# The near sum of a graph network: one-hot rows as weights and a folding matmul, or messages as weights in strips of 32 features

## What was changed

The messages of a tile become the weights, in four strips of 32 features at the four column positions, and the tile's one-hot rows (32 columns) stream against each strip. The result is features by nodes at once, and the four tiles add up in PSUM. That makes 16 float32 matmuls with 32 weight columns and 32 streamed columns for a near unit, where there were 4 with 32 weight columns and 128 streamed. ScalarE's copy, the folding matmul, their buffers and semaphores go, and VectorE's addition waits for the scatter itself. The diff, without the declarations and the making of `fold`:

```diff
+STRIP = 32
@@ ScalarE
                     nc.scalar.activation(x_act[s][:, :], x_act[s][:, :], ACT.Exp, scale=-1.0).then_inc(exp_done, 1)
-                    if u > 2 and is_near(u - 3):
-                        copy_part(m, p, u - 3)
...
-                def copy_part(m, p, u):
-                    a = near_steps.index(u)
-                    act.wait_ge(folded, count(m, p, near_steps, a - 2))
-                    act.wait_ge(scattered, done(m, p, u))
-                    nc.scalar.copy(part_sb[a % 2][:, :], p_near[:, 0:P]).then_inc(part_copied, 1)
@@ VectorE, add_near
-                    dve.wait_ge(folded, count(m, p, near_steps, a))
-                    nc.vector.tensor_tensor(now, p_near[:, P:P + NEAR], now, ALU.add).then_inc(near_added, 1)
+                    dve.wait_ge(scattered, done(m, p, u))
+                    nc.vector.tensor_tensor(now, p_near[:, 0:NEAR], now, ALU.add).then_inc(near_added, 1)
@@ TensorE, scatter
                         for t in range(UNIT_TILES):
-                            mm = nc.tensor.matmul(p_near[t * NEAR:(t + 1) * NEAR, 0:P], onehot[a % HOT_BUFS][:, t, :],
-                                                  msg[s][:, t * TILE:(t + 1) * TILE], start=True, stop=True,
-                                                  tile_position=(0, t * NEAR))
+                            for f in range(0, P, STRIP):
+                                mm = nc.tensor.matmul(p_near[f:f + STRIP, 0:NEAR],
+                                                      msg[s][:, t * TILE + f:t * TILE + f + STRIP], onehot[a % HOT_BUFS][:, t, :],
+                                                      start=(t == 0), stop=(t == UNIT_TILES - 1), tile_position=(0, f))
...
-                def fold_parts(m, p, u):
-                    a = near_steps.index(u)
-                    pe.wait_ge(part_copied, count(m, p, near_steps, a))
-                    nc.tensor.matmul(p_near[:, P:P + NEAR], part_sb[a % 2][:, :], fold[:, :], start=True, stop=True
-                                     ).then_inc(folded, 1)
...
                             lin(m, p, u + 2)
-                            if u > 1 and is_near(u - 2):
-                                fold_parts(m, p, u - 2)
                             edge_w(m, p, u)
```

More of the change, by code:

```diff
@@ L178, in gnn_resnorm @@
         row_no = kept("row_no", [P, 1])
-        fold = kept("fold", [P, NEAR])
         final_nodes = kept("final_nodes", [1, halves])
@@ L257, in gnn_resnorm @@
         msg = [kept(f"msg{s}", [P, UNIT]) for s in range(2)]
-        part_sb = [kept(f"part_sb{s}", [P, P]) for s in range(2)]
         h_all = xf_parts[0][:, :, :, :].rearrange("p b k f -> p (b k f)").bitcast(F32)
@@ L328, in gnn_resnorm @@
         hot_done = sem("hot_done")
-        part_copied = sem("part_copied")
-        folded = sem("folded")
         near_added = sem("near_added")
@@ L829, in near @@
                                 node_part(m, p, k, part)
-                        if is_near(units - 1):
-                            copy_part(m, p, units - 1)
                         for k, part in tail_parts:
@@ L878, in _ @@
             for raised in (lin_done, abs_done, exp_done, ln_done, ssp_done, w_done, w_biased, msg_done, scattered,
-                           picked, hot_done, part_copied, folded, near_added, win_added):
+                           picked, hot_done, near_added, win_added):
                 dve.sem_inc(raised, FREE)
@@ L897, in _ @@
             stepped(nc.vector.tensor_scalar(earlier[:, :, :], earlier_f[:, :, :], 0.0, None, ALU.is_gt))
[L898 to L902, removed]
             dve.wait_ge(loads, 80)
@@ L1435, in near @@
                                 node_part(m, p, k, part)
-                        if is_near(units - 2):
-                            fold_parts(m, p, units - 2)
                         scatter(m, p, units - 1)
-                        if is_near(units - 1):
-                            fold_parts(m, p, units - 1)
                         for k, part in tail_parts:
```

## What the kernel has to compute

```python
for l in range(6):
    W = ssp(edge_attr @ mlp_w1[l] + mlp_b1[l]) @ mlp_w2[l] + mlp_b2[l]   # ssp(v) = softplus(v) - log 2
    W = W * C[:, None]                                                   # C: cosine cutoff of edge_length
    xf = h @ conv_w1[l]
    msg = xf[src] * W
    agg = segment_sum(msg, dst, num_segments=N)
    x2 = agg @ conv_w2[l] + conv_b2[l]
    h = h + (ssp(x2) @ lin_w[l] + lin_b[l])
x = layernorm(x + h)
```

## Baseline

| what | value |
|---|---|
| time, median of 3 runs | 7478.44 us (7477.42 to 7482.5) |
| the profiled execution's own time | 7478.36 us |
| its span | 7476.5 us |
| TensorE matmuls busy | 6863.3 us (92% of the span), 51017 instructions |
| TensorE weight loads busy | 5098.6 us (68%) |
| VectorE busy | 6067.8 us (81%) |
| ScalarE busy | 4484.5 us (60%) |
| GpSimd busy | 5170.5 us (69%) |
| mean granted TensorE clock | 0.927 of full speed |
| near units in six layers (additions to `agg_t`, L1130) | 1098 |

### Its profile

How to read it: one execution, slowest core, us unless ns; L and a number is a source line. 1 busy time by engine, 2 the same in 40 slices (tenths; PEclk the granted TensorE clock), 3 DMA queues, 4 the chain that set the end, 5 groups by cost and what they waited for, 6 DMA issues and landing times. The chain is left out here.

```text
span 7476.5 us, 171086 instructions
## 1 busy us (share of the span) xinstructions
PE 6863.3 (92%) x51017; PEld 5098.6 (68%) x51017; DVE 6067.8 (81%) x12751; ACT 4484.5 (60%) x7960; POOL 5170.5 (69%) x5297
## 2 busy tenths in 40 slices
PE   1666789999999999999999999999999999999997
PEld 1333357777777777677777677777677777777775
DVE  5666568888878888788888788888788888888887
ACT  1222246666666666666666666666666666666665
POOL 2776757777567777577777577777577775777773
PEclk6555589999999999999999999999999999999998
DMA  5777755555555555455555455555455555555554
GB/s 135 212 220 219 226 146 155 153 154 152 142 142 154 155 154 154 132 151 155 153 156 150 132 154 155 154 151 152 131 156 154 154 151 138 146 153 155 154 153 138
DMA packets 907893, 1168.90 MB, mean 156 GB/s; under 512 B 240044, under 2 KB 584864, under 8 KB 903080
## 3 DMA queue, kind: packets, MB, share of 16 engines
q1 hardware_dynamic: 702418, 799.83, 34.5%
q0 software_dynamic: 169216, 340.01, 19.9%
q10 hardware_dynamic: 35350, 17.92, 0.8%
HBM read 997.29 MB, written 162.53 MB: 155 GB/s over the span
## 5 line engine op out<-in xcount | busy, mean ns | idle before, releaser
L723 POOL DMA_INDIRECT xg<-xf_rows,src_all x4392 | 4264.1, 971 | 1755.2 <-issue 1336.3
L1360 PEld LDWEIGHTS p_w<-w_sb,ssp 128*128 128x128 f32 x16176 | 2045.2, 192 | 453.3 <-issue 370.3
L1360 PE MATMUL p_w<-w_sb,ssp 128*128 128x128 f32 x16176 | 2227.6, 281 | 0.0
L1351 PE MATMUL p_lin<-attr_sb,w_sb 101*128 101x512 f32 x4048 | 2170.0, 617 | 56.3 <-DVE ssp L1095 32.5
L787 ACT ACTIVATE x_act<-p_lin 128x512 f32<-128x512 f32 x2024 | 1205.9, 596 | 1624.3 <-PE p_lin L1351 1586.8
L1086 DVE TENSOR_TENSOR w_edge<-p_w,b_all 128x512 f32<-128x512 f32 x2022 | 1378.9, 682 | 136.2 <-PE p_w L1360 110.1
L793 ACT ACTIVATE x_act<-x_act,half_col 128x512 f32<-128x512 f32 x2024 | 1463.3, 723 | 30.8
L1095 DVE SCALAR_TENSOR_TENSOR ssp<-p_lin,x_act 128x512 f32<-128x512 f32 x2023 | 1387.8, 686 | 25.2 <-ACT x_act L793 19.1
L789 ACT ACTIVATE x_act<-x_act 128x512 f32<-128x512 f32 x2024 | 1275.6, 630 | 63.8
L1394 PE MATMUL p_win<-slot_hot,msg 128*128 128x168 f32 x7392 | 1226.3, 309 | 36.2 <-DVE msg L1118 33.9
L1103 DVE TENSOR_SCALAR slot_hot<-node_no,slot_rel,slot_cut 128x168 f32<-128x168 f32 x3696 | 1170.1, 378 | 0.0
(11 more groups left out here) (148 smaller groups left out, 3371.1 us busy)
## 6 DMA issues: line engine op xcount, KB each, us to landing
attr_sb<-attr_t SPq DMA_DIRECT2D x1241, 200.0 KB
attr_sb<-slot_attr SPq DMA_DIRECT2D x927, 200.0 KB
pick<-slot_pick SPq DMA_DIRECT2D x844, 125.0 KB
onehot<-near_hot SPq DMA_DIRECT2D x1102, 64.0 KB
xg<-xf_rows,src_all POOLq DMA_INDIRECT x4392
slot_rows<-zeros SPq DMA_DIRECT2D x28, 1144.0 KB, 8.9
back<-slot_rows SPq DMA_DIRECT2D x154, 208.0 KB, 6.0
slot_attr<-turned SPq DMA_DIRECT2D x154, 200.0 KB
```

The lines of the kernel that those rows point to most:

```text
L723: nc.gpsimd.indirect_dma_start(out=xg[g % XG_BUFS][:, t * P:(t + 1) * P], out_offset=None, in_=xf_rows[p], in_offset=bass.IndirectOffsetOn ...
L1351: nc.tensor.matmul(p_lin[s][:, :], w1[w], attr_sb[j][0:lin_rows, :], start=True, stop=True).then_inc(lin_done, 1)
L1360: mm = nc.tensor.matmul(p_w[s][:, cols], ssp[s][:, cols], w2[p], start=True, stop=True)
```

## On the chip

New time over old: 0.9936, so faster.

The changed kernel takes 7432.07 us (7428.65 to 7434.33, 4 runs), where the kernel before took 7478.33 us in the same comparison: 46 us less, a ratio of 0.9936 with a 95% interval of 0.9920 to 0.9952. The profiled execution has a span of 7432.5 us.

The account below looks back on a forecast made before the run. TensorE was taken to bound the layers. For 1098 near units, 0.1 us more scatter less 0.2 us of folding gave about 100 us less, near 7390 us, with a range from 7270 to 7820 us.

Parts of the forecast that it names:

- The folding matmul's price: Folding matmul between `lin` and `edge_w`: removing it saves 0.2 us a near unit, about 220 us in all.
- one pair of steps: `lin` to `edge_w` starts: 1.11 us with a folding matmul between them, 0.87 us without, so 0.24 us.
- The scatter's price: Near scatter on TensorE: from 0.36 us to 0.4 to 0.5 us, 0.04 to 0.14 us more.
- eight overlapping rounds: Near scatter's 32 short pairs, if the four column positions still overlap: eight rounds of about 0.03 to 0.04 us.
- the going over to narrow weights and back: Near scatter: switching to narrow weights and back costs some 0.15 us, on top of the eight rounds.
- The main rival: Near scatter's short pairs don't overlap or have 0.03 us floors: plus 0.4 us a unit, near 7900 us; slower: 0.40.

## Looking back

### Why the prediction was right, and where it overrated the gain

**The main cause.** The kernel got faster, 7478.33 to 7432.07 us, because the folding matmul left TensorE, the engine that mainly sets the pace. With one matmul of its shape put back on constants, and still no copy on ScalarE, the time was 7488.22 us, where the kernel before took 7482.65 us in the same comparison: the whole gain was gone. The gain is only 46 us because TensorE then waits for VectorE more often. With VectorE's making of one-hot rows halved in both kernels, the same change was worth 142 us (7400.81 against 7258.39 us).

**What bounds it.** The forecast said that TensorE bounds the layers, that time taken from ScalarE is worth nothing, and that what TensorE issues counts at close to full price. The first holds only in the main: with half of VectorE's one-hot rows left out and TensorE's work as it was, the kernel before fell by 82 us (7482.65 to 7400.81 us), so VectorE held it back as well. The second holds as far as the runs show: the kernel with a matmul put back had no copy and no wait for it, and gained nothing. In the kernel before, the folding matmul's waits for the copy came to only 4.4 us between 1400 and 7200 us. As the strips were still paid in that kernel, a small share of the copy cannot be told from its time. The third is the step that failed. Taking the folding out and leaving the scatter as it was gained 61 us (7482.65 to 7421.72 us), against some 240 us that a folding matmul in each unit costs TensorE where nothing is waited for.

The gain is so low for a reason of order. In a reordered unit VectorE makes the one-hot rows (1.24 us) ahead of the bias and the message. In the changed kernel, where a reordered unit follows a near one and no node work stands between, VectorE takes 3.75 us on average from one activation to the next (3.34 us of it busy), while TensorE's own steps beside it (`lin`, `edge_w`, near scatter, `pick_x`) take 2.92 us (median; 3.02 us on average). VectorE falls behind there. It makes it good in the near units that follow, where it takes 2.09 us on average against a median of 3.02 us for `lin`, `edge_w` and window scatter (3.25 us on average, waits included). The window's scatter waits for just that late message, and in 834 of the 924 reordered units a folding matmul stood just before it in TensorE's order, with only `edge_w` between them. It filled time that is otherwise waited away. The steps around the window's scatter, which the change leaves alone, grew from 2083 to 2153 us; with VectorE relieved they shrank from 2005 to 1973 us. That difference, 101 us, is nearly the whole difference between a gain of 46 and one of 142 us. That VectorE takes the gain back is shown by these runs. That the place of the folding matmul in the order decides how much is read from the steps: no run put it elsewhere.

**The folding matmul's price.** The forecast took 0.24 us from one pair of steps and 0.2 us as an estimate, 220 us in all. The pair compared a `lin` behind a near scatter with one behind a window scatter, which differ without any folding: `lin` to `edge_w` takes 0.96 us behind a near scatter, 0.92 behind `pick_x` and 0.86 to 0.88 behind a window scatter. With the same step ahead, a folding matmul adds 0.14 us, 157 us in all with VectorE relieved. A further 0.08 us stands between `edge_w` and the scatter that follows it, whether that is a window's (medians of 0.97 against 0.89 us) or a near one (1.07 against 0.99 us). That is 0.22 us for each of 1086, or about 240 us. In the near units waits for VectorE's addition covered the second part even with VectorE relieved, so that 157 and 44 us, about 200, are all that shows in the sums of the relieved kernels. The estimate of 0.2 us was right by its size and wrong in where it came from, which is luck.

**The scatter's price.** The forecast had 0.04 to 0.14 us more than before, from eight overlapping rounds of 0.03 to 0.04 us and the going over to narrow weights and back. Measured from start to start ahead of `pick_x`, the scatter takes 0.394 us against 0.359: 0.035 us more, about 38 us for 1098 units. The 32 matmul records of one start 8 ns apart (0.46 us in all less 0.199 for the last, over 31 intervals). That is 0.26 us from the first start to the last, which agrees with the forecast's eight rounds of 0.03 to 0.04 us, and 0.13 us from the last start to `pick_x`. For its 0.15 us of going over the forecast had named no row. The scatter of before has such an end too: there 0.15 us lie between the first start and the last, and 0.21 us from the last start to `pick_x`. The main rival, no overlap or a floor of 0.03 us for each, with 1.0 us a scatter and 7900 us, did not come about. "TensorE: Matmul & The Clock Gate" of the Trainium skill has in "Back-to-back issue gap" a floor of about 25 ns for a matmul of 1 to 64 columns; that would make 0.8 us of 32, as an estimate from that page, and this trace shows 0.39. The same page of the Trainium skill has in "Measured speedup vs the span model" an issue cost of about 4 ns for each tile of a packed array; the 8 ns seen here, with a weight load beside each matmul, lie nearer to that.

**The sum.** Forecast: 0.1 us for the scatter less 0.2 us for folding, 1098 times, about 100 us, near 7390 us, "with VectorE and the order of the work as before". (Taken from 7478 us, 100 us less is 7378, so the 7390 is 12 us above its own sum.) By the sizes measured TensorE alone would have gained about 200 us (240 less 38), twice the forecast, and about 155 us of that did not reach the end. Two errors of opposite sign, a scatter priced too high and waits for VectorE left out, brought 7390 us within 42 us of the measured 7432 us, inside the range of 7270 to 7820 us. The direction was right for the forecast's reason; that the size came so near is luck.

### What to carry to other kernels

When a second engine is busy for 85% of the time beside the engine that bounds, look at where work is removed, not only how much: line up both engines' steps over one unit of each kind, and take little for work that stands shortly before a wait for the other engine. To price a step from the timeline, compare places with the same step ahead of it, and follow it to the step behind the next: here that second place had 0.08 of 0.22 us. Matmuls with 32 weight columns that rotate over the four column positions can be short as well without costing much: quadrupling their number at a quarter of the length added 10% to the time that the scatter holds TensorE.

### What the runs showed of the hardware

Thirty-two weight loads of 32 columns and 32 matmuls of 32 columns, at four column positions in turn, passed through TensorE in 0.39 us; loads start 7.7 ns apart (0.35 us less 0.112, over 31).

In the stretch from 500 to 1000 us, ahead of the layers, the granted clock reads 0.50 in the changed kernel, which is the 1.2 GHz level, and 1.00, the 2.4 GHz level, in the changed kernel with VectorE relieved. Yet TensorE is busy for 337.54 us in the one and 339.22 us in the other:

```profile
500.00:1000.00 500.00, 337.54 (x887) 158.73 (x885) 293.74 (x718) 100.77 (x247) 312.00 (x307) 0.50 0.70 209
```

```profile
500.00:1000.00 500.00, 339.22 (x887) 159.32 (x887) 290.39 (x707) 103.64 (x251) 311.07 (x307) 1.00 0.71 210
```

The engine's durations there do not follow the granted clock, and the first gathers of the layers start at 998.2 and 992.2 us, so that at most 6 us of the 174 us between these two kernels lie ahead of the layers. Whole times say the same: of four runs of the relieved changed kernel one had a mean granted clock of 0.990 and 7253.06 us, and three had 0.922 or 0.923 and 7257.48 to 7259.77 us. Why two kernels with the same work in that stretch differ in it was not looked into.
